# Layer 1's edge keys: identity product on TensorE, or an addition on VectorE in every second block

## What was changed

In blocks with b = 1 and b = 3, `keys` leaves out the four products with the identity, and so doesn't wait for the gather. `offer` waits for it instead and adds the edge product onto the gathered key in place, adds the result onto the second part of the rows, and multiplies the key by the query, each after the one before has finished. ScalarE's copy of queries waits on the multiplication (`multiplied`) in place of `used`. Blocks 0 and 2 are as before.

```diff
+    SHIFTED = (1, 3)
...
                 def ask(c, h, b, v):
...
-                        act.wait_ge(used, n - 1)
+                        act.wait_ge(multiplied, n - 1)
...
                 def keys(c, h, b):
                     n = c * B + b
+                    added_here = b not in SHIFTED
                     pe.wait_ge(attrset[b], c * 16 * GP + 16 * GP)
-                    pe.wait_ge(gathered[h * B + b], (c - h) * 8 * G + 16 * G)
+                    if added_here:
+                        pe.wait_ge(gathered[h * B + b], (c - h) * 8 * G + 16 * G)
...
-                            pe.matmul(to(v * PAIR + w), attr[half, b, w * P:(w + 1) * P], we[half], start=True, stop=False)
-                        for v in range(GP):
+                            mm = pe.matmul(to(v * PAIR + w), attr[half, b, w * P:(w + 1) * P], we[half], start=True, stop=not added_here)
+                        for v in range(GP if added_here else 0):
...
                 def offer(c, h, b):
                     n = c * B + b
                     dve.wait_ge(keyed, n + 1)
-                    dve.wait_ge(copied, (n + 1) * GP)
                     mine = rows[0:P, h, b * G:(b + 1) * G]
+                    key = mine[:, :, 0:D]
                     k = ps_k[b % 2][0:P, :]
-                    dve.tensor_tensor(mine[:, :, 0:D], k.rearrange("p (u d) -> p u d", u=G), asked[:, b % 2], ALU.mult).then_inc(multiplied, 1)
                     v = mine[:, :, D:].rearrange("p u (h c) -> p u h c", h=H)[:, :, :, 0:C]
-                    dve.tensor_tensor(v, v, k.rearrange("p (u h c) -> p u h c", u=G, h=H), ALU.add).then_inc(used, 1)
+                    if b in SHIFTED:
+                        dve.wait_ge(gathered[h * B + b], (c - h) * 8 * G + 16 * G)
+                        dve.tensor_tensor(key, key, k.rearrange("p (u d) -> p u d", u=G), ALU.add).then_inc(used, 1)
+                        dve.wait_ge(used, n + 1)
+                        dve.tensor_tensor(v, v, key.rearrange("p u (h c) -> p u h c", h=H), ALU.add).then_inc(valued, 1)
+                        dve.wait_ge(copied, (n + 1) * GP)
+                        dve.wait_ge(valued, shift_at(c, b))
+                        dve.tensor_tensor(key, key, asked[:, b % 2], ALU.mult).then_inc(multiplied, 1)
+                    else:
+                        dve.wait_ge(copied, (n + 1) * GP)
+                        dve.tensor_tensor(key, k.rearrange("p (u d) -> p u d", u=G), asked[:, b % 2], ALU.mult).then_inc(multiplied, 1)
+                        dve.tensor_tensor(v, v, k.rearrange("p (u h c) -> p u h c", u=G, h=H), ALU.add).then_inc(used, 1)
```

More of the change, by code:

```diff
@@ L1043, in blend_phase @@
         factor = ps_t[0:P, 392:392 + H]
-        staged, setup, broad, hot_ts, hotset, keyed, askset, copied, used, multiplied, scored = (
-            sem(n) for n in ("staged", "setup", "broad", "hot_t", "hot", "keyed", "askset", "copied", "used", "multiplied", "scored"))
+        staged, setup, broad, hot_ts, hotset, keyed, askset, copied, used, valued, multiplied, scored = (
+            sem(n) for n in ("staged", "setup", "broad", "hot_t", "hot", "keyed", "askset", "copied", "used", "valued", "multiplied", "scored"))
         turned, scanned, rowed, carried, begun, colled, peaked, returned, fading, faded, factored, gapped, weighed = (
@@ L1289, in _, with shift_at @@
                 BEGUN = 4
+                def shift_at(c, b):
+                    return c * len(SHIFTED) + SHIFTED.index(b) + 1
                 def offer(c, h, b):
@@ L1316, in message @@
                     n = c * B + b
-                    dve.wait_ge(used, n + 1)
+                    if b in SHIFTED:
+                        dve.wait_ge(valued, shift_at(c, b))
+                    else:
+                        dve.wait_ge(used, n + 1)
                     v = rows[0:P, h, b * G:(b + 1) * G, D:].rearrange("p u (h c) -> p u h c", h=H)
```

## What the kernel has to compute

```python
def _L1_gnn_ref(x, edge_index, edge_attr, Wq, bq, Wk, bk, Wv, bv, We, Wskip, bskip):
    ...
    e = (edge_attr @ We.T).reshape(-1, HEADS, OUT_CH)      # 8 heads of 32
    k_e = k[src] + e
    v_e = v[src] + e
    alpha = jnp.einsum('ehc,ehc->eh', q[dst], k_e) / jnp.sqrt(jnp.float32(OUT_CH))
    ...                                                     # softmax over the edges of one dst
    out = jax.ops.segment_sum(v_e * w[:, :, None], dst, num_segments=n)
```

## Baseline

| | before |
|---|---|
| median of 3 runs | 4217.28 us (4215.06 to 4227.4) |
| the profiled execution: its time, its span | 4212.25 us, 4210.5 us |
| PE / DVE / ACT / POOL busy over the span | 66% / 55% / 38% / 43% |
| 1600 to 2200 us, inside layer 1: PE / DVE / POOL busy | 559.51 / 460.36 / 297.64 us of 600 |
| same stretch: granted TensorE clock | 0.99 of full |

### Profiler output for the unedited kernel

How to read it: one execution, slowest core, us unless ns; L and a number is a source line. 1 busy time by engine, 2 the same in 40 slices (tenths; PEclk the granted TensorE clock), 3 DMA queues, 4 the chain that set the end, 5 groups by cost and what they waited for, 6 DMA issues and landing times. The chain is left out here.

```text
span 4210.5 us, 58269 instructions
## 1 busy us (share of the span) xinstructions
PE 2784.2 (66%) x13550; PEld 2135.8 (51%) x13551; DVE 2315.2 (55%) x5425; ACT 1598.2 (38%) x3613; POOL 1806.1 (43%) x1951
## 2 busy tenths in 40 slices
PE   1222239999445999999999436877775237777781
PEld 0212129999312666666666235656554236666660
DVE  5001016667453677777777624555557715555567
ACT  0000014444211455545555224555553225555552
POOL 4777760000002244445545035666662056666650
PEclk6555569999777999999999666676777657666665
DMA  2000000000124355555555033444441234444431
GB/s 91 1 1 1 1 1 1 1 2 1 38 55 134 94 154 151 153 153 154 156 153 157 22 96 92 114 112 111 111 110 45 44 111 119 114 113 112 117 83 31
DMA packets 212767, 348.44 MB, mean 83 GB/s; under 512 B 101684, under 2 KB 144077, under 8 KB 212430
## 3 DMA queue, kind: packets, MB, share of 16 engines
q0 software_dynamic: 91904, 245.16, 22.7%
q1 hardware_dynamic: 120783, 102.38, 8.6%
HBM read 321.49 MB, written 27.81 MB: 83 GB/s over the span
## 5 line engine op out<-in xcount | busy, mean ns | idle before, releaser
L1517 POOL DMA_INDIRECT t_rows<-table_h,t_istage x896 | 853.9, 953 | 482.9 <-issue 275.4
L1604 PE MATMUL t_pso<-t_rows,t_hot 125*125 125x272 f32 (+1 forms) x1792 | 692.4, 551 | 102.9 <-DVE t_rows L1643 47.5
L1103 POOL DMA_INDIRECT b_rows<-table_kv,b_istage x448 | 479.6, 1070 | 424.6 <-PE b_pso L1240 300.7
L1604 PEld LDWEIGHTS t_pso<-t_rows,t_hot 125*125 125x125 f32 x1792 | 458.2, 268 | 222.9 <-issue 99.4
L372 POOL DMA_INDIRECT rotation_list<-r_pstage,r_istage x400 | 394.3, 986 | 142.2 <-issue 138.6
L511 ACT COPY r_neu<-r_psn 128x384 f32<-128x384 f32 (+2 forms) x448 | 183.9, 418 | 587.4 <-remote 310.2
L1590 PEld LDWEIGHTS t_pss<-node_scores,t_hot_t 125*125 125x125 f32 x1792 | 309.3, 261 | 56.3 <-issue 52.0
L1590 PE MATMUL t_pss<-node_scores,t_hot_t 125*125 x1792 | 309.5, 304 | 37.0 <-issue 34.3
L534 PE MATMUL r_psn<-r_neu 128*128 128x128 f32 x768 | 163.3, 296 | 255.7 <-ACT r_neu L511 129.4
L1653 DVE TENSOR_TENSOR acc<-acc,t_pso 125x272 f32 (+1 forms) x448 | 193.2, 431 | 248.5 <-remote 91.0
L1165 ACT COPY b_asked<-b_psq 125x512 f32<-125x512 f32 x224 | 131.0, 585 | 509.2 <-PE b_psq L1204 397.8
(11 more groups left out here) (381 smaller groups left out, 5435.7 us busy)
## 6 DMA issues: line engine op xcount, KB each, us to landing
t_places<-targets SPq DMA_DIRECT2D x56, 488.3 KB
t_rows<-table_h,t_istage POOLq DMA_INDIRECT x896
b_attr<-in_attr_t SPq DMA_DIRECT2D x224, 62.5 KB
b_places<-targets SPq DMA_DIRECT2D x28, 488.3 KB
b_rows<-table_kv,b_istage POOLq DMA_INDIRECT x448
table_h<-d_stage SPq DMA_DIRECT2D x50, 132.8 KB
rotation_list<-r_pstage,r_istage POOLq DMA_INDIRECT x400
rotation_list<-l_pad SPq DMA_DIRECT2D x1, 4806.0 KB, 14.1
```

The source lines that it names most:

```text
L1103: pool.indirect_dma_start(out=rows[:, h, s, :], out_offset=None, in_=table, in_offset=bass.IndirectOffsetOnAxis(ap=istage[:, h, s:s + 1], ...
L1517: pool.indirect_dma_start(out=rows[:, r, s, :], out_offset=None, in_=table, in_offset=bass.IndirectOffsetOnAxis(ap=istage[:, r, s:s + 1], ...
L1604: mm = pe.matmul(ps_o[b % 2][0:P, at:at + mw], hot[:, r, b * G + u, :], rows[0:P, r, b * G + u, 0:mw], start=u % PAIR == 0, stop=u % PAIR ...
```

## A guess before measuring

The gather and, in step 3, VectorE's chunk-border chain were taken to bound the kernel, not TensorE. Onto the unchanged time came 11 us of VectorE delay and a few us of lost clock: 4232 us, range 4205 to 4275.

## Measured

Run time went up by 1.4%.

The changed kernel takes 4279.83 us (median of 6 runs, 4270.16 to 4283.22) against 4217.75 us (6 runs): 62.1 us longer, a ratio of 1.0141 with a 95% interval of 1.0127 to 1.0156. The profiled execution has a span of 4270.3 us.

A forecast was written before the change was run, and what follows sets the result against it.

The forecast's parts named there:

- step 3: Shifted step of a chunk beside the chunk border; VectorE's chain, not TensorE, was to set the pace, overrunning by some 0.4 us.
- step 0: Step of a chunk keeping the identity product; its sums' end lets the rows be refilled, 9 us before step 2's keys.
- the 130 us of TensorE's saved products: Identity products taken out of 56 blocks, 2.3 us a block; not expected to shorten the kernel.
- step 2: Step of a chunk keeping the identity product; its keys wait for the gather, 9 us after the sums of step 0.
- step 1: Other shifted step of a chunk; VectorE's additions were to fall into idle time there, as they need no queries.
- for a few us more: Layer 1: the idler TensorE may lose part of its clock, 0.99 before, lengthening the kernel by a few us.
- some 11 us: Chunk border: VectorE's additions overrun a slack of 1.65 us by some 0.4 us, in 28 chunks.
- the next chunk's message: VectorE work at the chunk border, ahead of the sums of step 0; step 3's additions were to push it, slack 1.65 us.
- about 2.0 us: Extra VectorE time per shifted block: one more addition of 1.21 us, plus waits between its three operations of 0.31 us each.

## Looking back

### Why the prediction was right in direction and wrong in size

The main cause: with the identity products gone from the block whose keys are made beside the chunk border, TensorE waits for VectorE just ahead of the sums of that step, step 3 (0.25, 1.43 and 0.40 us in the chunk read), and its granted clock falls to 0.50, for 9.5 us in that chunk. The fall comes in nearly every chunk: in 24 of 28 the border product behind these sums takes some 0.57 us instead of 0.37 us. Those 9.5 us lie on the ring that sets the chunk's time, from the sums of step 3 over the sums of step 0, the gather that they release and the keys that wait for it to the next sums of step 3: the sums of step 3 take 3.85 us instead of 2.02 us, and from them to the sums of step 0 it takes 12.63 us instead of 9.76 us. On average a chunk takes 37.42 us instead of 35.11 us, and 27 times 2.31 us is 62.4 us, where 62.1 us were measured. With useless products put in the place of the missing ones, and VectorE's additions kept, the kernel took 4229.98 us and the clock of layer 1 was 0.98 instead of 0.87; with the products left out and no additions at all it took 4284.03 us at 0.87.

Point by point:

- That the 130 us of TensorE's saved products would not reach the end: right. The gather, from the sums of step 0 to the keys of step 2, took 9.03 us before and 9.05 us after. With only the block shifted whose keys are made in step 1, the kernel took 4219.4 us, no difference, and TensorE's idle time for the gather rose from 10.3 to 25.4 us in 510 us.
- That in step 3, beside the chunk border, VectorE sets the pace: right, and there lies the harm. The forecast took TensorE's time there as free to lose; the stretch from the keys of step 2 to the sums of step 3 did stay at 13.58 us for 13.65 us. But the wait it made was paid afterwards.
- That the idler TensorE may lose part of its clock, "for a few us more", some 4 us of the 4232 us: this term failed. That the clock would fall was right; the term had no working but the mean clock of the stretch, 0.99, and no place for the fall. It measures 50 us as the difference between the change without and with useless products in the place of the missing ones (4279.83 - 4229.98), and 67 us with the products left out alone (4284.03 - 4217.28). A share of the clock averaged over 600 us can't show that a fall comes at one place of a 37 us ring, on its critical stretch. The Trainium skill, in "TensorE: Matmul & The Clock Gate", section "HAM oscillation — how this bites in real kernels", tells of a loop that waits for a transfer in every pass and so starts every pass at the lower clock. The trace agrees that the fall comes back in nearly every pass, with sums of 3.85 us in place of 2.02 us; but here it came behind several short waits for VectorE, the longest 1.43 us, and not behind the wait for the gather, 1.93 us.
- That VectorE's additions cost some 11 us by delaying the next chunk's message: with useless products on TensorE, where only the additions are left, the kernel took 12.7 us more by the medians, with an interval of 0.00 to 0.36%, 0 to 15 us. This fits, but by the times it isn't told apart from nothing. In the trace of that kernel the step shows: the message of the chunk read ended at 1927.03 + 1.25 = 1928.28, and TensorE stood idle for 0.64 us, until the sums of step 0 began 0.14 us after that end (the profile names nothing for this wait). In the change itself the message ended at 1934.35 + 1.25 = 1935.60 and the sums, late by the clock, began only at 1937.88: in that chunk the additions held nothing up. So there this cost lies hidden behind the clock's, where the forecast adds the two.

```profile
1927.03 1.25 DVE L1341 TENSOR_TENSOR b_rows<-b_rows,b_weight 125x1056 f32<-125x1056 f32 x1
1928.42 2.02 PE L1245 MATMUL b_pso<-b_rows,b_hot 125*125 125x264 f32 x8 [0.64 <-issue]
```

```profile
1934.35 1.25 DVE L1339 TENSOR_TENSOR b_rows<-b_rows,b_weight 125x1056 f32<-125x1056 f32 x1
1937.88 2.05 PE L1243 MATMUL b_pso<-b_rows,b_hot 125*125 125x264 f32 x8
```

- That a shifted block costs VectorE about 2.0 us: too much, as the waits between its operations were put at 0.31 us each. The rows below, VectorE's timeline of an unshifted block and then of the block shifted in step 1 in the kernel after, show starts 1.25 us apart, where an operation that waits for nothing starts 1.13 us after the one before it (1900.76 and 1901.90, or 1901.90 and 1903.03, in an unshifted block).

```profile
1900.76 1.23 DVE L1315 TENSOR_TENSOR b_rows<-b_psk,b_asked 125x1024 f32<-125x1024 f32 x1 [2.88 <-ACT b_asked L1166]
1901.90 1.21 DVE L1316 TENSOR_TENSOR b_rows<-b_rows,b_psk 125x1024 f32<-125x1024 f32 x1
1903.03 1.21 DVE L1322 TENSOR_REDUCE b_score<-b_rows 125x32 f32<-125x1024 f32 x1
...
1906.63 1.22 DVE L1307 TENSOR_TENSOR b_rows<-b_rows,b_psk 125x1024 f32<-125x1024 f32 x1
1907.88 1.23 DVE L1309 TENSOR_TENSOR b_rows<-b_rows 125x1024 f32<-125x1024 f32 x1
1909.14 1.22 DVE L1312 TENSOR_TENSOR b_rows<-b_rows,b_asked 125x1024 f32<-125x1024 f32 x1
1910.40 1.22 DVE L1322 TENSOR_REDUCE b_score<-b_rows 125x32 f32<-125x1024 f32 x1
```

From the first operation to the reduction it takes 3.77 us in the shifted block and 2.27 us in the other: 1.5 us more, not 2.0 us.

### What to carry to other kernels

Work taken from TensorE where another engine sets the pace isn't free: it becomes a wait, and if the clock falls in it, the products behind it take nearly twice as long (here 3.85 us for 2.02 us), so ask which of those are on the critical ring. Look for the fall by the durations of one and the same product at each place of the loop (here 374 and 575 ns, 2.02 and 3.85 us), since a mean clock over the stage hides where it comes. To tell a lost clock from a longer chain, put useless products where the useful ones were: if the kernel gets faster and the granted clock comes back, it was the clock.

### What the runs showed of the hardware that was not expected

- In the kernel after, waits of 0.25, 1.43 and 0.40 us, with only small products between them (lines 1263, 1264 and 1234), came before the clock fell; 1.93 us of waiting in one piece, for the gather in step 2 of the same chunk, did not lower it, as the products behind it took 0.70 and 1.13 us. What makes the difference was not tried.
- Once fallen, the clock stayed in that chunk at 0.50 for 9.5 us with TensorE busy for 9.45 us of them, and was 1.00 behind that.
- A VectorE operation on 1024 elements that waits for the one just before it started 0.12 us later than one that doesn't (1.25 us for 1.13 us; medians 1.24 to 1.26 us against 1.13 to 1.14 us between 1500 and 2300 us of the kernel after); the 0.31 us seen between two additions on 264 elements doesn't carry over.
